# Edge sorting with split ranks between weight products, edge indices inside other stages, path statistics reordered

### What is the reference?

```python
def layernorm(x): m, v = mean(x, -1), var(x, -1); return (x - m) / sqrt(v + 1e-5)

h = maximum(layernorm(x), 0)                       # layer 0, GIN
h2 = h + segment_sum(h[src], dst)                  # (1 + eps) * h, eps = 0
y = relu(batch_norm(relu(batch_norm(h2 @ W1 + b1)) @ W2 + b2))
x = x + h + y
h = maximum(layernorm(x), 0)                       # layer 1, two GCN convolutions, with self loops
x = x + gcn(relu(gcn(h, W1)), W2)                  # segment_sum(dis[src]*dis[dst]*(h@W)[src], dst) + b
h = maximum(layernorm(x), 0)                       # layer 2, 64 paths over 16 segments of 32
edge_out[:, i3] += coeff * h[src].reshape(-1, 16, 32)[:, i1] * edge_attr.reshape(-1, 16, 32)[:, i2]
x = x + segment_sum(edge_out, dst)
h = maximum(layernorm(x), 0)                       # layer 3
h_out = segment_mean(h[src] - edge_attr, dst)      # and h_in, with src and dst exchanged
h_neigh = h_out @ WO.T + WO_b + h_in @ WI.T + WI_b
z = concat(h @ WS.T + WS_b, h_neigh) @ mlp_w.T + mlp_b
x = x + where(z >= 0, z, prelu_a * z)
```

### What was edited?

In `sort_edges` the scanned counts, the permutation's one-hot tiles and the moved values are bf16, as high and low parts (the sum of two parts is taken in PSUM, or as 128 times high plus low). The bias row comes first on TensorE, and ranks and permutation stand in halves between the weight products. The target index is made in the first `sum_segments`, the source index in `gin_down`; `index_sources` is gone. In `path_products` the statistics of the groups two batches ahead come earlier in VectorE's and ScalarE's order. The diff, cut to its core:

```diff
 sort_edges, TensorE:
                 pe.wait_ge(mlp_copied, 2 * DC)
-                for i in range(3 * DC):
...
-                    for j in range(DC):
-                        mm = nc.tensor.matmul(bank(i)[:], weights[:, n % 2, j, c * P:(c + 1) * P], mlp_t[:, (DC if n else 0) + j, :], ...)
                 pe.wait_ge(widened, 1)
-                pe.wait_ge(taken, 3 * DC - 2)
                 for j in range(2 * DC):
-                    mm = nc.tensor.matmul(bank(3 * DC)[:], wide[:, j, :], mlp_t[:, j, :], ...)
+                    mm = nc.tensor.matmul(bank(0)[:], wide[:, j, :], mlp_t[:, j, :], ...)
                 mm.then_inc(constant, 1)
-                pe.wait_ge(scanned, 1)
-                for four in range(ET // 4):
...
-                        mm = nc.tensor.matmul(psum[four % 4][:, j * P:(j + 1) * P], hit[...], count[:, :, tile], start=True, stop=True)
-                pe.wait_ge(taken, 3 * DC)
-                for tile in range(ET):
...
-                    mm = nc.tensor.matmul(psum[6][:, 0:3 * ET], at_lo[:, tile, :], values[:, :, tile, :], ...)
+                fold(0, 2)
+                pe.wait_ge(summed, 1)
+                fold(2, 4)
+                for half in range(2):
+                    pe.wait_ge(lows_made, half + 1)
+                    pick(5 * half, 5 * half + 5)
+                fold(4, 6)
+                arrange(0)
+                fold(6, 8)
+                arrange(1).then_inc(arranged, 1)
+                fold(8, 10)
                 pe.wait_ge(tabled, 1)
...
+                fold(10, 12)
+                def pick(first, last):
+                    for four in range(first, last):
+                        if four >= 4:
+                            pe.wait_ge(ranked, 4 * (four - 3) + 8)
...
+                            nc.tensor.matmul(place, hit[...], count_high[:, :, tile], start=True, stop=False)
+                            mm = nc.tensor.matmul(place, hit[...], count_low[:, :, tile], start=False, stop=True)
+                def arrange(half):
+                    pe.wait_ge(placed, half + 1)
+                    for tile in range(half * ET // 2, (half + 1) * ET // 2):
+                        mm = nc.tensor.matmul(psum[4][:, 0:6 * ET], at_lo[:, tile, :], values[:, tile]..., ...)
 sort_edges, ScalarE:
+                take(0, 3)
+                a.wait_ge(scanned, 1)
+                for half in range(2):
+                    nc.scalar.copy(count_high[:, :, tiles], count[:, :, tiles]).then_inc(highs_made, 1)
+                take(3, 6)
...
+                take(6, 3 * DC)
 sort_edges, VectorE (the target index that followed is taken out here):
+                for half in range(2):
+                    v.wait_ge(highs_made, half + 1)
+                    nc.vector.tensor_tensor(count_low[:, :, tiles], count[:, :, tiles], count_high[:, :, tiles], ALU.subtract).then_inc(lows_made, 1)
+                for half in range(2):
...
+                    nc.vector.tensor_tensor(at_hi[:, tiles], ...)
+                    for c in range(6):
+                        nc.vector.tensor_tensor(values[:, tiles, c], at_hi[:, tiles], payload[:, c // 3, c % 3, tiles]..., ALU.mult)
+                    nc.vector.tensor_tensor(at_lo[:, tiles], ...).then_inc(placed, 1)
 sum_segments (first=True in the first of them only):
             def _(pl):
+                if first:
+                    index_masks(nc, pl, index)
...
+                if first:
+                    index_cut_rows(nc, pl, t, index)
 VectorE:
+                    def start(g, par, i):
...
+                            for early in range(3):
+                                index_diagonals(nc, v, t, index, early)
...
+                            index_ends_vector(nc, v, t, index, psum[7])
+                        coefficients(g, par, i)
+                    def body(g, par, i, nxt):
+                        if nxt:
+                            coefficients(*nxt)
+                        if first and g + 3 < EG:
+                            index_diagonals(nc, v, t, index, g + 3)
+                        if first and g + 2 < EG:
+                            index_same(nc, v, t, index, g + 2, psum[6])
...
+                        index_nodes(nc, v, t, index, psum[7])
 TensorE:
+                    if first and g + 2 < EG:
+                        index_spread(nc, pe, t, index, g + 2, psum[6])
-                    pe.wait_ge(copied, tiles_two_before(g))
+                        pe.wait_ge(copied, tile_done(g, k) - banks)          # banks is 6 in the first, 8 in the others
 gin_down, VectorE:
+                def start(g, par, i, slot, lap, tail):
+                    source_keys(nc, v, t, source)
+                    source_row(nc, v, t, source, psum[7])
+                    halve(g, par, i, slot, lap, tail)
...
+                    if g == 0:
+                        source_digits(nc, v, t, source)
+                    elif g == 1:
+                        source_low_digits(nc, v, t, source)
+                    elif g < GT:
+                        source_compare(nc, v, t, source, g - 2)
+                    elif nxt:
+                        for four in range(3 * (g - NG + GT) + 2, min(3 * (g - NG + GT) + 5, EG)):
+                            source_compare(nc, v, t, source, four)
+                node_groups(v, start, body)
+                source_nodes(nc, v, t, source)
+                source_shares(nc, v, source, psum[0])
 TensorE, around its groups:
+                nc.tensor.transpose(psum[7][0:ET, 0:P], source.keyf[:], t.ident[:]).then_inc(source.crossed, 1)
+                pe.wait_ge(source.row_made, 1)
...
+                pe.wait_ge(biased, tiles_two_before(NG))
+                source_counts(nc, pe, source, psum[0])
 SyncE: source_row_copies (the key row to DRAM and back to all partitions) in group 1, keep_source_shares at the end
+def source_compare(nc, v, t, x, four):
...
+    nc.vector.tensor_tensor(t.same[1][:, 4 * four:4 * four + 4, :], rows, ..., ALU.is_equal)
+    for j in range(4):
...
+        nc.vector.scalar_tensor_tensor(x.masked[...], rows[:, j], x.keyf[:, tile:tile + 1], x.over[:], ALU.is_equal, ALU.mult, accum_out=...)
+    for j in range(2):
+        nc.vector.scalar_tensor_tensor(t.same_next[:, pair, :], rows[:, 2 * j + 1], x.keyf[...], t.ones[:], ALU.is_equal, ALU.mult, accum_out=...)
 path_products, VectorE:
                     products(batch)
+                    if batch + 2 < BATCHES:
+                        statistics(2 * batch + 4)
                     if batch:
                         v.wait_ge(summed, BT * batch)
                     for n in range(4, 8):
                         v.wait_ge(closed, 8 * batch + n + 1)
                         nc.vector.tensor_copy(o_bank(n), bank(n)).then_inc(taken_v, 1)
                     if batch + 2 < BATCHES:
-                        coefficients(batch + 2)
+                        statistics(2 * batch + 5)
+                        for g in (2 * batch + 4, 2 * batch + 5):
+                            norm_coefficients(nc, v, norm, g, g % 2, GT)
 path_products, ScalarE:
                     for k in range(BT):
                         col = batch * BT + k
+                        if k % GT == 0 and batch + 2 < BATCHES:
+                            g = 2 * batch + 4 + k // GT
+                            norm_root(nc, a, norm, t, g, g % 2, GT)
                         a.wait_ge(summed, col + 1)
                         nc.scalar.copy(h[:, col, :], bank(k)).then_inc(copied, 1)
                     if batch + 2 < BATCHES:
-                        apply(batch + 2)
+                        for g in (2 * batch + 4, 2 * batch + 5):
+                            apply(g)
 the program:
-        sum_segments(nc, t, x, t.seg_in, "ginseg", True)
+        sum_segments(nc, t, x, t.seg_in, "ginseg", True, first=True)
...
-            index_sources(nc, t, src)
```

More of the change, by code:

```diff
@@ L171, in make_tables @@
     t.eps = sb("eps", [P, 1], F32)
-    t.rowiota = sb("rowiota", [P, P], F32)
+    t.rowiota_b, t.keyf = sb("rowiota_b", [P, P], BF16), sb("keyf", [P, ET], F32)
     t.partiota = sb("partiota", [P, 1], F32)
-    t.same = [sb(f"same{q}", [P, ET, P], BF16) for q in range(2)]
-    t.same_next = sb("same_next", [P, ET // 2, P], BF16)
+    t.same = [sb("same", [P, ET, P], BF16)]
     t.last = [sb("last", [P, NB], I32)]
@@ L362, in _, with fold @@
                 nc.tensor.matmul(psum[3][0:NB, 0:1], before[:], rowsum[:], start=True, stop=True).then_inc(offset_made, 1)
-                pe.wait_ge(mlp_copied, 2 * DC)
-                for i in range(3 * DC):
[L366 to L370, removed]
-                    for j in range(DC):
-                        mm = nc.tensor.matmul(bank(i)[:], weights[:, n % 2, j, c * P:(c + 1) * P], mlp_t[:, (DC if n else 0) + j, :], start=j == 0, stop=j == DC - 1)
-                    mm.then_inc(produced, 1)
+                def fold(first, last):
+                    for i in range(first, last):
+                        n, c = i // DC, i % DC
```

(177 more changed lines are left out.)

419 lines of the change are left out of this document (167 added, 252 removed).

### What did one profiled run look like?

How to read it: one execution, slowest core, us unless ns; L and a number is a source line. 1 busy time by engine, 2 the same in 40 slices (tenths; PEclk the granted TensorE clock), 3 DMA queues, 4 the chain that set the end, 5 groups by cost and what they waited for, 6 DMA issues and landing times. The chain is left out here.

```text
span 3237.8 us, 37921 instructions
## 1 busy us (share of the span) xinstructions
PE 2556.9 (79%) x11615; PEld 2006.3 (62%) x11615; DVE 1953.3 (60%) x4430; ACT 1211.3 (37%) x2007; POOL 941.4 (29%) x941
## 2 busy tenths in 40 slices
PE   7557999994999994333599957896688389993999
PEld 4426888883888872331377726775456178882887
DVE  4646556554544446885588706675666267642887
ACT  2063444442334331665455531111212043442554
POOL 0132111105500002204222143222843245552433
PEclk9678999997999995657799978998798699996999
DMA  3175555537666643886677488896654456775774
GB/s 137 41 252 183 191 172 182 171 112 259 226 243 232 222 150 113 312 303 220 236 234 233 150 276 277 277 312 211 216 129 95 104 179 206 207 129 134 245 251 160
DMA packets 258381, 646.38 MB, mean 200 GB/s; under 512 B 28671, under 2 KB 31941, under 8 KB 245168
## 3 DMA queue, kind: packets, MB, share of 16 engines
q1 hardware_dynamic: 157044, 353.76, 31.4%
q0 software_dynamic: 60400, 168.04, 20.4%
q10 hardware_dynamic: 40800, 122.89, 9.8%
HBM read 380.71 MB, written 263.89 MB: 199 GB/s over the span
## 5 line engine op out<-in xcount | busy, mean ns | idle before, releaser
L154 PE MATMUL down_ps<-down_zh,down_wl 128*128 128x512 f32 (+1 forms) x640 | 250.5, 391 | 42.4 <-DVE down_zl L1390 42.4
L154 PE MATMUL gcn_rps<-gcn_wh,gcn_al 128*128 128x512 f32 x632 | 251.4, 398 | 10.4 <-DVE gcn_al L1620 10.3
L154 PE MATMUL up_yps<-up_ah,up_wl 128*128 128x512 f32 (+1 forms) x640 | 249.3, 389 | 1.4 <-DVE up_al L1132 1.4
L155 PE MATMUL down_ps<-down_zl,down_wh 128*128 128x512 f32 (+1 forms) x640 | 250.3, 391 | 0.0
L156 PE MATMUL down_ps<-down_zh,down_wh 128*128 128x512 f32 (+1 forms) x640 | 250.2, 391 | 0.0
L156 PE MATMUL up_yps<-up_ah,up_wh 128*128 128x512 f32 (+1 forms) x640 | 248.0, 388 | 0.0
L156 PE MATMUL gcn_rps<-gcn_wh,gcn_ah 128*128 128x512 f32 x632 | 247.0, 391 | 0.0
L155 PE MATMUL gcn_rps<-gcn_wl,gcn_ah 128*128 128x512 f32 x632 | 246.8, 391 | 0.0
L155 PE MATMUL up_yps<-up_al,up_wh 128*128 128x512 f32 (+1 forms) x640 | 246.0, 384 | 0.0
L1383 DVE CAST down_zh<-down_z 128x512 fp32r<-128x512 f32 (+1 forms) x160 | 69.2, 432 | 244.7 <-PE down_ps L156 223.5
L1904 PE MATMUL path_total<-path_term,ident 128*128 128x256 f32 x640 | 151.3, 397 | 60.7 <-DVE path_term L1844 60.5
(11 more groups left out here) (428 smaller groups left out, 6562.9 us busy)
## 6 DMA issues: line engine op xcount, KB each, us to landing
y<-up_y ACTq DMA_DIRECT2D x38, 1024.0 KB, 3.9
down_z<-y SPq DMA_DIRECT2D x19, 2048.0 KB
sides<-down_const SPq DMA_DIRECT2D x20, 1024.0 KB
seg_a<-gcnseg_out SPq DMA_DIRECT2D x20, 1024.0 KB, 5.9
msg_attr<-attr_sorted SPq DMA_DIRECT2D x20, 1024.0 KB, 7.1
up_x<-in_x SPq DMA_DIRECT2D x19, 1024.0 KB, 5.5
y<-down_y ACTq DMA_DIRECT2D x19, 1024.0 KB, 4.6
out_x<-in_x SPq DMA_DIRECT2D x19, 1024.0 KB, 8.1
```

The costliest lines, as they stand in the source:

```text
L154: nc.tensor.matmul(out, wl, ah, start=first, stop=False)
L155: nc.tensor.matmul(out, wh, al, start=False, stop=False)
```

### How fast was the old version?

| what | us |
|---|---|
| median of three runs (lowest, highest) | 3227.47 (3226.67, 3228.75) |
| the profiled execution, its own time | 3239.47 |
| its span in the trace | 3237.8 |
| TensorE busy (share of the span) | 2556.9 (79%) |
| VectorE busy | 1953.3 (60%) |
| ScalarE busy | 1211.3 (37%) |
| mean granted TensorE clock | 0.886 |
| 0 to 143 us (sorting): TensorE busy, VectorE busy, granted clock | 106.5, 86.8, 0.86 |
| 1212 to 1270 us: TensorE busy, VectorE busy, granted clock | 25.8, 40.4, 0.62 |
| 2250 to 2540 us (path products): TensorE busy, VectorE busy, granted clock | 213.6, 181.8, 0.84 |

### What happened to the run time?

New time over old: 0.9713, so faster.

| what | before | after |
|---|---|---|
| median, us | 3228.11 (3226.67 to 3230.25, 4 runs) | 3135.57 (3133.61 to 3138.40, 4 runs) |
| ratio, 95% interval | | 0.9713, 0.9697 to 0.9730 |
| profiled execution, own time (span), us | 3239.47 (3237.8) | 3136.64 (3134.6) |
| TensorE, VectorE busy, us | 2556.9, 1953.3 | 2517.4, 1963.0 |

The kernel is 92.5 us faster by the medians. The next table dates the stages by the first instruction of a kind in each trace, in us; the last column is what was saved since the mark above.

What follows compares the result with a forecast made beforehand. Each barrier-closed stage was taken to last as long as its last engine; sorting 25, masks -2, source stage 46, its remaining end work -5 and path products 15 sum to 79 us saved, so 3149 us, range 3130 to 3174 us.

Steps and rivals of the forecast that it cites:

- each of the three stages is relieved at its last engine: Sorting, sources and path products: a barrier-closed stage is worth what its last engine takes; 79 us in sum.
- the case of added work in lockstep: Slower case: VectorE's added work paces other engines, 36 us in the GIN product; near 3250 us, chance of slower 0.03.
- the counts, shares and store at that stage's end cost 5 us: End of the second GIN product: source-index work left there costs 5 us, against 46 us from the vanished stage.
- the copies of the banks still hold TensorE, so 5 us a batch: Path products: with the root moved ahead, bank copies limit the gain to 5 us in each of three batches, 15 us.
- 25 minus 2: Sorting: the new order saves 25 us, less 2 us for GpSimd's masks ahead of the first gather.
- the path that was counted: Sorting: scan 52 us, split 8 us, first half to 75, products and permutation to 111, last store about 118 us.
- The masks: Made on GpSimd ahead of the first gather, they cost 2 us.

Runs made afterwards that it cites:

- the four variants: Changed kernel with one part undone each: source index in own stage, ratio 0.9867; roots after copies, 0.9783; weight products first, 0.9752; target index in own stage, 0.9799.

### Why was the prediction right where it was, and where its terms were off?

The forecast was 3149 us (3130 to 3174), 79 us less; measured were 3135.57 us, 92.5 us less. That each of the three stages is relieved at its last engine held; two terms were too small, each because of a step that failed, and in sorting two errors of the path cancelled.

The main cause is that two index computations left the critical path: of the 87.4 us that the traces show, the source index is 45.6 us and the target index about 16 us; the new order in sorting is 6.5 us and the path products are 19.0 us. Before the change the source index had a stage of its own, whose length VectorE set (from 1212 to 1270 us it was busy for 40.4 us, TensorE for 25.8 us at a mean granted clock of 0.62). Inside the second GIN product it is hidden, because there TensorE sets the pace and VectorE waits for it. The product's stretch before, then after (stretch, its length, busy us and instructions of TensorE, its weight loads, VectorE, ScalarE and GpSimd, granted clock, DMA share, GB/s):

```profile
770.60:1210.40 439.80, 439.80 (x1919) 355.48 (x1920) 205.26 (x394) 163.43 (x235) 69.40 (x68) 0.99 0.63 226
```

```profile
748.00:1186.70 438.70, 438.68 (x1919) 357.83 (x1920) 236.43 (x531) 163.62 (x235) 81.20 (x68) 0.99 0.64 232
```

TensorE is busy throughout, and VectorE took on 31.2 us of work there without making it longer; the case of added work in lockstep, which the forecast priced at 36 us, did not come. With the stage put back alone, 45.5 us returned between the product's start and the next stage, and the product itself stayed at 439 us. The target index stood at the end of sorting, where VectorE was the last engine. Put into a stage of its own it delays the first gather by 23.6 us; inside the first segment sum it lengthens that stage by 0.6 us, beside 2.3 us for masks ahead of the first gather.

**The step that failed for the sources**: "the counts, shares and store at that stage's end cost 5 us". They cost 0.9 us (6.7 against 5.8 us from the last matmul to the next batch norm). The counts ran from 1186.8 to 1189.2 us, while VectorE was still making the last statistics and the nodes (1186.5 to 1189.3 us); only the two share operations, 1.3 us, and the store lay behind. The forecast added work that overlapped the end of other engines. So the term was 45.5 us, not 41 us.

**The step that failed for the path products**: "the copies of the banks still hold TensorE, so 5 us a batch". Measured were 19.0 us in the stage, and 17.8 us came back when the roots alone were put behind the copies. From bank copy to bank copy the three batches went from 55.9, 52.4 and 52.4 us to 47.6, 47.7 and 46.4 us, so 8.3, 4.7 and 6.0 us. It was right that VectorE's wait for the root set the length of a boundary. But the copies hold nothing there: before, TensorE had cleared its banks and then stood 5.75, 6.75 and 6.74 us for VectorE's first product, and after the change it goes on at once (0, 0.42 and 0.20 us). Timeline of TensorE at the first boundary, before, then after:

```profile
2329.75 1.90 PE L1897 MATMUL path_total<-path_nothing_row 1*128 1x512 bf16 x8
2337.39 7.83 PE L1904 MATMUL path_total<-path_term,ident 128*128 128x256 f32 x24 [5.75 <-DVE path_term L1844]
```

```profile
2247.44 1.89 PE L2073 MATMUL path_total<-path_nothing_row 1*128 1x512 bf16 x8
2249.27 13.00 PE L2080 MATMUL path_total<-path_term,ident 128*128 128x256 f32 x59
```

From the bank copy to TensorE's first product behind the boundary it took 19.0, 19.7 and 20.8 us before and 13.1, 13.6 and 13.4 us after. These are 19.3 us, the whole gain of the stage. From there to the next bank copy it took 36.9, 32.7 and 31.6 us before and 34.5, 34.1 and 33.0 us after, together no less. The granted clock in these products did rise; behind the first boundary, before and then after (the same columns as above):

```profile
2337.00:2373.00 36.00, 32.49 (x129) 24.89 (x130) 26.63 (x64) 3.28 (x6) 17.87 (x13) 0.93 0.62 152
```

```profile
2249.00:2283.00 34.00, 30.73 (x134) 23.65 (x133) 26.64 (x63) 6.19 (x10) 20.27 (x16) 1.00 0.74 180
```

Behind the other two it rose from 0.94 and 0.90 to 1.00, and the products took 1.4 us longer each. So the clock is not what the forecast lacked; it is TensorE's idle time at the boundary, 19.2 us before and 0.6 us after, where the forecast counted 15 us.

**Sorting** came as forecast, 22.8 us against 25 minus 2, though not by the path that was counted. The first half of ranks and one-hot tiles was to end at 75 us and ended at 78.7 us; TensorE was back at the products at 81.7 us and ended them at 115.2 us, not 111 us. The last copy, store and barrier behind them took 5.8 us, where about 9 us had been counted, and so the stage ended within 1 us of the forecast. That the two errors cancel is luck. The masks cost 2.3 us, forecast 2 us. With all products put first again the gather moved by only 6.5 us: most of the stage's gain, 16.2 us, is the target index that left it, since the keys were then ready as late as before the change (124.15 against 123.76 us) and the way from them to the first gather was 5.7 us and not 22.3 us.

**The bf16 parts** bought no time on VectorE's chain: 42.1 us from the first rank to the keys with them, 41.0 us with float32, at the same order of products. VectorE's rows show it, first before, then after (view by tile):

```profile
L496 DVE TENSOR_TENSOR sort_hrow_i<-sort_at_hi,sort_payload x3: 1818/1819/1824, 104.9 to 108.4; 128x1600 f32<-128x1600 f32 x3
```

```profile
L507 DVE TENSOR_TENSOR sort_hrow_i<-sort_at_hi,sort_payload x12: 981/983/991, 70.5 to 89.8; 128x800 bf16<-128x800 bf16 x12
```

An element costs 1.1 to 1.2 ns in either type, and the split doubles their number, 5.5 to 11.8 us. One operand of each is a value spread over the row by a step of zero. The source index of before had a product of three bf16 operands with step one within a tile, and 512 elements took 0.42 us there, against 0.69 us for a float32 product of as many. The Trainium skill, "VectorE: DVE Perf Modes", section "What auto-detection actually checks", says that the doubled mode is taken if every tensor is 16-bit with step plus or minus one; the trace agrees, 1.82 us for 1,600 elements in float32 and 0.98 us for 800 in bf16. On TensorE the permutation did get cheaper, 4.4 us in two halves against 11.5 us. Part of that is the granted clock, 1.00 in both halves, and 0.50 in the first 4 us of before.

About 5 us of the 92.5 us are not assigned: the medians are five more than the three places in the traces, and unchanged stages differ by as much from one execution to another. On the second chip the four variants lay by their ratios 4 to 6 us further above the changed kernel than by their stages, as if the gain were that much smaller there; the changed kernel was not run on it, so this stays open.

### What carries over to other kernels?

A stage between barriers that keeps one engine busy was worth nearly its whole length here, since its work fitted into that engine's waits in a neighbour stage; read the neighbour's pace from what its waits are for, and count at its end only what comes after the last work of all engines. Before a second engine is put down as the next limit, read from the rows whether it stands idle at that point: at the path products' boundaries TensorE did. When a stage gains little from a new order, look for the engine that now ends it: sorting is now ended by TensorE's products, which stand still through the ranks. A narrower type is no gain by itself; the rows of the operation, per element and with its operands' steps, say whether it is.

### What did the runs show of the hardware that was not expected?

The matmuls that pick the ranks run at 0.267 us from start to start at either clock level. With all products first they begin at the full clock (2.4 GHz), straight behind busy TensorE; in the changed kernel they run at 1.2 GHz, after the idle 6.71 us. Timeline of TensorE with the products first, then the granted clock of its first ranks, then that of the ranks of the changed kernel:

```profile
79.95 0.45 PE L365 MATMUL sort_ps<-sort_krow_i,sort_hit 80*128 80x128 bf16 x1
80.22 0.45 PE L364 MATMUL sort_ps<-sort_krow_i,sort_hit 80*128 80x128 bf16 x1
80.48 0.45 PE L365 MATMUL sort_ps<-sort_krow_i,sort_hit 80*128 80x128 bf16 x1
```

```profile
79.70:81.70 2.00, 2.00 (x9) 0.96 (x8) 0.00 (x0) 0.58 (x1) 0.00 (x0) 1.00 0.23 94
```

```profile
60.00:75.00 15.00, 15.00 (x58) 7.45 (x57) 10.33 (x45) 0.00 (x0) 0.00 (x0) 0.50 0.01 2
```

The clock fell while TensorE stayed busy: with the products first it was 1.00 from 79.7 to 84.0 us, 0.53 from 84.0 to 88.0 us and 0.50 from 88.0 to 92.0 us, and TensorE was busy by the profile in all of these 12.3 us. A tile's two bf16 matmuls take 0.53 us, no less than the two float32 records of before (80 records from 80.5 to 100.3 us, about 0.5 us a tile). They read the counts one element in every 80 bytes, while the permutation reads 240 neighbours in 0.11 us a matmul (2.21 us for 20, at granted clock 1.00). That the step is what costs was not tested. The Trainium skill, "SBUF — State Buffer", section "Door 1: The DMA port swizzle", says that SBUF is read by lines of 16 bytes and that each access to a new line pays; these rows fit that, since each element lies on a line of its own, but no run here separates it.
